# Where the compare "id equals node number" takes its node numbers from, in a four-layer graph network on one core

## The chip, the cores and the metric

The kernel runs as one program on one core of a Trainium2 chip. The metric is device time in microseconds (us); durations of single instructions are partly given in nanoseconds (ns). Engine names in the profile: PE is TensorE (PEld its weight loads), DVE is VectorE, ACT is ScalarE, POOL is GpSimd, SP is SyncE.

## The reference

There are 12,500 nodes with 32 features and 400,000 edges (`src`, `dst`, sorted by `dst`), 16 + 2 attributes per edge. Four graph layers follow each other, each with a residual and a layer norm:

```
x = layernorm(x + attention(x, src, dst))      # layer 0: exp(leaky(s_src[src] + s_dst[dst]) - max), segment sums
x = layernorm(x + flows(x, edges, attr_16))    # layer 1: MLP per edge in both directions, segment sums, MLP per node
x = layernorm(x + spline(x, edges, attr_2))    # layer 2: B-spline weights, segment sums over src
x = layernorm(x + sage(x, src, dst))           # layer 3: segment mean of x[src] over dst, dense, relu
```

Each layer reads node rows per edge (a gather) and adds edge rows per node (a segment sum).

## The kernel before, in words

Nodes are cut into 98 blocks of 128. Edges are handled in chunks of 512, as 4 columns (`TPC`) of 128 partitions. In a chunk that has been sorted, all edges belong to one block of nodes. A segment sum over a chunk is then four matmuls against a one-hot matrix. That matrix, `on` (128 edges by 4 by 128 nodes), is made by VectorE with one `tensor_tensor` compare in `by_edge` (L173): the node numbers 0 to 127, `iota_n` (bf16, in SBUF, repeated for the four columns), against the ids of the edges within their block, `rel` (bf16, in SBUF, repeated over 128).

The stages that matter here run one after the other. Each engine has its own instruction stream, and the engines signal each other through semaphores. `staggered` writes out the order of an engine's steps by hand: in each turn of the loop the steps run in the order of the list, each with a lag in chunks.

- **Ranking and placing** (784 chunks; code L449 to L634). For each edge its slot in the sorted order is worked out, and GpSimd's `put` (L498) writes the edge's record to that slot with four indirect DMAs per chunk, whose offsets it reads from `slot` in SBUF. VectorE's turn before is: `pick` (L612), `one_hots` (in 5 of 8 chunks the compare `ge` L574, which takes two SBUF inputs, then the two block one-hots L579, which take two SBUF inputs each), `turned` (L587), `place` (L618), `move_places` (L593, L597), `as_index` (L624, L627), `earlier` (L605). Records come in by `load` (L484), eight chunks ahead of their reuse.
- **Layer 0's sums** (stage `e`, 944 chunks; L899 to L1021). GpSimd's `fetch` (L930) gathers the source rows, TensorE reads node values through one-hots (L960), VectorE forms the logits (L988, L999, L1010), ScalarE the exponentials, VectorE weighs the rows (L993), makes `on_e` (L173), and adds the sum (L133) of what TensorE multiplied (L970).
- **Three collections** of 944 chunks each: `fb` and `pb` by `collect_by_feature` (L1294; eight buffers) and `xd` by `collect` (L1232; four buffers, bf16). Per chunk: ScalarE copies a column of indices (waits until the buffer is free again), GpSimd gathers the rows with one indirect DMA (L1309, L1247), TensorE multiplies with `on_...` (L1332, L1270), VectorE adds the result to the block's sums (L133, L1289) and makes the next `on_...` (L173).
- Stages `sb` and `sa` of layer 0 (L665 to L875) have the same kind of gather by GpSimd, but VectorE's long instructions there (L169, L863) take one input from PSUM.
- Layer 1's own flow stage calls `by_edge` too (L1488) and stays as it is.

Of the kernel before, what the change touches and what calls it, by code (L numbers as in the profile page):

```python
# [10 lines left out]
ALU = mybir.AluOpType  # L11
# [3 lines left out]
P = 128  # L15
# [3 lines left out]
NB = -(-N // P)  # L19
# [37 lines left out]
def build(nc, t):  # L57

    with ExitStack() as top:
# [67 lines left out]
        def cols(tensor, c, n):  # L127

            return tensor[:, bass.ds(c * n, n)]
# [38 lines left out]

            return nc.vector.tensor_scalar(out, rows, node_id[:, 0:1], None, ALU.is_equal)  # L169

        def by_edge(out, rel, c):

            return nc.vector.tensor_tensor(out, iota_n[:].unsqueeze(1).to_broadcast([P, TPC, P]),  # L173
                                           cols(rel, c, TPC).unsqueeze(2).to_broadcast([P, TPC, P]), ALU.is_equal)

        def split(dve, rest, parts, step, v):
# [40 lines left out]
        with ExitStack() as placing:  # L217
# [231 lines left out]
            with ExitStack() as ctx:  # L449
# [28 lines left out]
                with nc.Block() as block:  # L478
# [86 lines left out]
                    @block.vector  # L565
                    def _(dve):
                        dve.sem_inc(onT_ok, 2)
                        dve.sem_inc(places_ok, 2)
                        dve.sem_inc(masked_ok, 2)
                        dve.sem_inc(picked_ok, 2)  # L570

                        def one_hots(c, u, r):
                            if r in IN_TURNS:
                                dve.tensor_tensor(ge[:, r % RING, :].rearrange("k (i p) -> k i p", i=QUAD),  # L574
                                                  iota_n[0:NB + 1, :].unsqueeze(1).to_broadcast([NB + 1, QUAD, P]),
                                                  cell_from[:, bass.ds(index_of(u, r), QUAD)].unsqueeze(2)
                                                  .to_broadcast([NB + 1, QUAD, P]), ALU.is_ge)
                            for out, s in ((on_dst, 1), (on_src, 0)):
                                last = dve.tensor_tensor(out[:, r], iota8[:, :, 0:TPC], cols(blk2[:, s, :], c, TPC)  # L579
                                                         .unsqueeze(1).to_broadcast([P, NB, TPC]), ALU.is_equal)  # L580
                            last.then_inc(on_ok, 1)

                        def turned(c, u, r):
                            dve.wait_ge(spread_ok, c + 1)
                            went_on(dve, dve_went_on)
                            dve.wait_ge(looked, c + 1)
                            dve.tensor_scalar(onT[:, r % RING, :], ps_i[r % 2][0:NB, :], node_id[0:NB, 0:1], None,  # L587
                                              ALU.is_equal).then_inc(onT_ok, 1)

                        def move_places(c, u, r):  # L590
                            dve.wait_ge(U_ok, c + 1)
                            if r in IN_TURNS:
                                dve.tensor_reduce(shifts[:, r, :], ps_u[r % 2][:, XI:XI + 3 * QUAD].rearrange(  # L593
                                    "p (i w) -> p i w", w=3), AX, ALU.add)
                            went_on(dve, dve_went_on)
                            dve.wait_ge(places_ok, c + 2)
                            dve.tensor_tensor(places[0:NB, r], ps_u[r % 2][0:NB, 0:TPC * NB].rearrange(  # L597
                                "b (j k) -> b j k", j=TPC), places[0:NB, (r - 1) % DEEP, TPC - 1, :].unsqueeze(1)
                                .to_broadcast([NB, TPC, NB]), ALU.add).then_inc(places_ok, 1)

                        def earlier(c, u, r):
                            dve.wait_ge(same_ok, c + 3)
                            went_on(dve, dve_went_on)
                            dve.wait_ge(looked, c + 3)
                            dve.tensor_tensor(same[:, r % 2, :].rearrange("q (j p) -> q j p", j=TPC),  # L605
                                              ps_s[r % 2][:].rearrange("q (j p) -> q j p", j=TPC),
                                              upper[:].unsqueeze(1).to_broadcast([P, TPC, P]),
                                              ALU.mult).then_inc(masked_ok, 1)

                        def pick(c, u, r):  # L610
                            dve.wait_ge(looked, c + RING + 1)
                            dve.tensor_tensor(picked[:, r % 2], ps_l[r % 2][:, 0:TPC * NB].rearrange(  # L612
                                "p (j k) -> p j k", j=TPC), on_src[:, r].rearrange("p k j -> p j k"),
                                ALU.mult).then_inc(picked_ok, 1)

                        def place(c, u, r):
                            dve.wait_ge(picked_ok, c + 3)
                            dve.tensor_reduce(place_of[:, r, :], picked[:, r % 2], AX, ALU.add).then_inc(found, 1)  # L618

                        def as_index(c, u, r):  # L620
                            dve.wait_ge(found, c + 1)
                            went_on(dve, dve_went_on)
                            dve.wait_ge(rec_ok, c + 1)
                            dve.tensor_copy(slot[:, r, :], place_of[:, r, :]).then_inc(slot_ok, 1)  # L624
                            if r in IN_TURNS:
                                dve.wait_ge(places_ok, c + 3)
                                dve.scalar_tensor_tensor(out=idx_all[:, bass.ds(index_of(u, r), QUAD)], in0=shifts[:, r, :],  # L627
                                                         scalar=node_id[:, 0:1], in1=last_group[:].to_broadcast([P, QUAD]),
                                                         op0=ALU.add, op1=ALU.min)

                        staggered(dve, (5, pick), (0, one_hots), (1, turned), (5, place), (2, move_places), (5, as_index), (3, earlier),
                                  ring=DEEP)

            clear_semaphores()  # L634

# [264 lines left out]
        with ExitStack() as ctx:  # L900
# [7 lines left out]
            H = sbuf(ctx, "H_e", [P, RING, TPC, D + 1])  # L908
            ps_g = [psum(ctx, f"ps_g_e{k}", 512) for k in range(2)]
            ps_s = [psum(ctx, f"ps_s_e{k}", 512) for k in range(2)]  # L910
            rows_in, onT_in = sems(ctx, "e_rows", DEEP), sems(ctx, "e_onT", DEEP)
            names = ("e_idx", "e_got", "e_lin", "e_logit", "e_shift", "e_exp", "e_H", "e_on", "e_sum", "e_add", "e_tick")
            idx_ok, got, lin_ok, logit_ok, shift_ok, exp_ok, H_ok, on_ok, summed, added, tick = (sem(ctx, n) for n in names)
            with nc.Block() as block:
# [33 lines left out]

                @block.tensor
                def _(pe):  # L950
                    pe.sem_inc(summed, RING)

                    def read_nodes(c, u, r):
# [23 lines left out]
                def _(dve):  # L977
                    dve.memset(sums_T[:], 0.0)
                    dve.sem_inc(H_ok, DEEP)
                    dve.sem_inc(added, 2)  # L980
                    dve.sem_inc(shift_ok, 2)

                    def linear(c, u, r):
# [18 lines left out]
                    def by_edges(c, u, r):  # L1002
                        if reused(c, DEEP):
                            dve.wait_ge(summed, c - DEEP + RING + 1)
                        by_edge(on[:, r], dst_rel, c).then_inc(on_ok, 1)

                    def shift(c, u, r):
                        dve.wait_ge(logit_ok, c + 1)
# [223 lines left out]
        def collect(name, source, idx_table, rel, blk, width, dt, sums):  # L1232

            with ExitStack() as ctx:
                idx = sbuf(ctx, f"idx_{name}", [P, RING, 1], I32)
                rows = sbuf(ctx, f"rows_{name}", [P, RING, TPC, width], dt)
                on = sbuf(ctx, f"on_{name}", [P, RING, TPC, P], dt)
                ps_s = [psum(ctx, f"ps_s_{name}{k}", 512) for k in range(2)]
                rows_in = sems(ctx, f"{name}_in")
                on_ok, summed, added, idx_ok, tick = (sem(ctx, f"{name}_{n}") for n in ("on", "sum", "add", "idx", "tick"))  # L1240
                with nc.Block() as block:
# [18 lines left out]

                    @block.tensor
                    def _(pe):
                        pe.sem_inc(summed, RING)

                        def sum_up(c, u, r):
# [10 lines left out]
                    @block.vector  # L1276
                    def _(dve):
                        dve.sem_inc(added, 2)

                        def by_edges(c, u, r):  # L1280
                            dve.wait_ge(summed, c + 1)
                            by_edge(on[:, r], rel, c).then_inc(on_ok, 1)

                        def add(c, u, r):
                            load_blocks(dve, blk, c, r)
# [8 lines left out]
        def collect_by_feature(name, source, idx_table, rel, blk, width, sums, fresh=True):  # L1294

            with ExitStack() as ctx:
                idx = sbuf(ctx, f"idx_{name}", [P, DEEP, 1], I32)
                rows = sbuf(ctx, f"rows_{name}", [P, DEEP, TPC, width])
                on = sbuf(ctx, f"on_{name}", [P, DEEP, TPC, P])
                ps_s = [psum(ctx, f"ps_s_{name}{k}", 512) for k in range(2)]  # L1300
                rows_in = sems(ctx, f"{name}_in", DEEP)
                on_ok, summed, added, idx_ok, tick = (sem(ctx, f"{name}_{n}") for n in ("on", "sum", "add", "idx", "tick"))
                with nc.Block() as block:
# [18 lines left out]

                    @block.tensor
                    def _(pe):
                        pe.sem_inc(summed, DEEP)

                        def sum_up(c, u, r):
# [11 lines left out]
                    def _(dve):  # L1339
                        if fresh:  # L1340
                            dve.memset(sums[:], 0.0)
                        dve.sem_inc(added, 2)

                        def by_edges(c, u, r):
                            dve.wait_ge(summed, c + 1)
                            by_edge(on[:, r], rel, c).then_inc(on_ok, 1)

                        def add(c, u, r):
                            load_blocks(dve, blk, c, r)
# [695 lines left out]
```

## Time and profile before

| | |
|---|---|
| Time, median of 3 runs | 21968.16 us (21961.81 to 21981.75) |
| The profiled execution: its time | 21961.12 us |
| its span | 21959.4 us |
| VectorE busy | 14912.7 us (68%) |
| GpSimd busy | 10813.1 us (49%) |
| TensorE busy (matmul) | 18190.3 us (83%) |

No engine is busy throughout. Shares over the whole span are averages over some twenty stages with different limits, so the rows below are taken stage by stage. Busy time of GpSimd counts the indirect DMA instruction on the engine (making its descriptors), not the transfer. "issue" as the end of an idle stretch means that the profile shows nothing that the engine waited for.

### The profile page before, as it was taken

What the parts mean: (1) busy time and instruction counts of PE and PEld (TensorE: products, weight loads), DVE (VectorE), ACT (ScalarE), POOL (GpSimd) and SP (SyncE); (2) the same over time, 40 slices, a digit from 0 to 9 for tenths busy, and PEclk for the clock granted to TensorE, in tenths of its full rate; (3) what the DMA queues carried; (4) which work ended last, traced back from release to release, by engine and by line L of the source; (5) the groups of instructions that cost most, each with busy time, mean ns of one, the idle gap of its engine ahead of it and who ended that gap; (6) DMA issues with size and microseconds to landing.
All of it is one profiled execution on the core that took longest, in us unless ns stands there. A gap on an engine that the chain in (4) does not pass through costs nothing. (4 is left out here: it accounts for less than half of the span.)

```text
span 21959.4 us, 646255 instructions
## 1 busy us (share of the span) xinstructions
PE 18190.3 (83%) x170338; PEld 15607.1 (71%) x170339; DVE 14912.7 (68%) x35240; ACT 6064.6 (28%) x21497; POOL 10813.1 (49%) x12590
## 2 busy tenths in 40 slices
PE   9887877778888879888899998779999987778433
PEld 9777777766667767767777777667999986555322
DVE  7777777765459978865555555666888876656665
ACT  0111111113335532224433332113444431134211
POOL 0677777776656656610033334762222247700575
PEclk9655555555569999989999999998999999955555
DMA  3000000003356664444477775342333321312223
GB/s 121 20 24 24 24 24 24 24 23 86 89 109 170 170 127 125 124 106 183 183 221 229 229 228 155 102 88 61 84 84 85 84 68 49 48 59 84 73 70 57
DMA packets 2158238, 2163.01 MB, mean 99 GB/s; under 512 B 365594, under 2 KB 1863514, under 8 KB 2150490
## 3 DMA queue, kind: packets, MB, share of 16 engines
q1 hardware_dynamic: 1634906, 1330.94, 19.8%
q0 software_dynamic: 387328, 769.26, 15.6%
q10 hardware_dynamic: 135936, 61.93, 1.0%
q8 instruction: 39, 0.64, 0.0%
q14 instruction: 29, 0.24, 0.0%
HBM read 1330.55 MB, written 830.18 MB: 98 GB/s over the span
## 5 line engine op out<-in xcount | busy, mean ns | idle before, releaser
L498 POOL DMA_INDIRECT edges_a<-rec_s,slot x3136 | 3296.0, 1051 | 1590.6 <-issue 1579.0
L1411 POOL DMA_INDIRECT rows<-flow_src,idx x944 | 905.9, 960 | 3076.6 <-ACT idx L1421 3053.5
L557 PE MATMUL ps_l<-places,onT_s 98*128 98x98 f32 x6272 | 1932.6, 452 | 0.0
L1247 POOL DMA_INDIRECT rows_xd<-x_src,idx_xd x944 | 1015.9, 1076 | 1616.8 <-ACT idx_xd L1257 1405.9
L557 PEld LDWEIGHTS ps_l<-places,onT_s 98*128 98x128 f32 x6272 | 1723.0, 336 | 33.5 <-issue 0.2
L1742 PE MATMUL ps_v<-w_lo,U_lo 128*128 128x160 f32 x7552 | 1721.1, 310 | 0.0
L1744 PE MATMUL ps_v<-w_hi,U_hi 128*128 128x160 f32 x7552 | 1642.5, 299 | 0.0
L1497 DVE TENSOR_TENSOR pre<-ps_h,rows 128x512 f32<-128x512 f32 x944 | 652.8, 691 | 940.5 <-PE ps_h L1462 921.3
L930 POOL DMA_INDIRECT rows_e<-s_src_rows,idx_e x944 | 1010.2, 1070 | 548.3 <-issue 354.7
L836 PE MATMUL ps_s_sa<-ident,rows_sa 128*128 128x128 f32 x7552 | 1097.7, 289 | 198.2 <-DVE s_max L872 126.0
L612 DVE TENSOR_TENSOR picked<-ps_l,on_src_s 128x392 f32<-128x392 f32 x784 | 444.0, 566 | 1191.0 <-PE ps_l L559 1191.0
L1332 PE MATMUL ps_s_pb<-on_pb,rows_pb 128*32 128x128 f32 x7552 | 958.9, 273 | 339.7 <-DMA rows_pb<-spline_msgs,idx_pb 287.6
L1744 PEld LDWEIGHTS ps_v<-w_hi,U_hi 128*128 128x128 f32 x7552 | 1230.9, 190 | 0.0
L1332 PE MATMUL ps_s_fb<-on_fb,rows_fb 128*65 128x128 f32 x7552 | 980.2, 276 | 285.9 <-DMA rows_fb<-flow_back,idx_fb 225.3
L169 DVE TENSOR_SCALAR onT_sb<-ps_i_sb,node_id 128x512 bf16<-128x512 f32 x944 | 708.4, 750 | 743.8 <-PE ps_i_sb L163 734.8
L1270 PE MATMUL ps_s_xd<-rows_xd,on_xd 128*128 128x96 bf16 x3776 | 462.1, 273 | 905.3 <-DMA rows_xd<-x_src,idx_xd 835.6
L1742 PEld LDWEIGHTS ps_v<-w_lo,U_lo 128*128 128x128 f32 x7552 | 1205.0, 190 | 0.0
L799 POOL DMA_INDIRECT rows_sa<-s_src_rows,idx_sa x944 | 890.8, 944 | 627.8 <-ACT idx_sa L813 354.8
L548 PE MATMUL ps_same<-onT_sb 98*128 98x128 bf16 x3136 | 475.0, 306 | 854.5 <-ACT onT_sb L514 854.5
L695 POOL DMA_INDIRECT rec_sb<-edges_a,idx_sb x944 | 890.1, 943 | 580.6 <-issue 306.6
L836 PEld LDWEIGHTS ps_s_sa<-ident,rows_sa 128*128 128x128 f32 x7552 | 920.6, 191 | 357.6 <-DVE s_max L872 253.9
L970 PE MATMUL ps_s_e<-on_e,H_e 128*33 128x128 f32 x7552 | 1025.7, 280 | 158.7 <-DVE sums_T L133 127.1
(284 smaller groups left out, 48712.6 us busy)
## 6 DMA issues: line engine op xcount, KB each, us to landing
flow_src<-rows_fs SPq DMA_DIRECT2D x944, 256.0 KB
onT<-dst_one_hots SPq DMA_DIRECT2D x1888, 128.0 KB
flow_back<-H SPq DMA_DIRECT2D x944, 130.0 KB
dst_one_hots<-onT_sa SPq DMA_DIRECT2D x944, 128.0 KB
onT_e<-dst_one_hots SPq DMA_DIRECT2D x944, 128.0 KB
rec<-edges_a SPq DMA_DIRECT2D x1888, 64.0 KB
x_src<-rows_xs SPq DMA_DIRECT2D x944, 96.0 KB
s_src_rows<-rows_sb SPq DMA_DIRECT2D x944, 66.0 KB
```

Of the source, the lines that this page charges most:

```text
L498: pool.indirect_dma_start(rows_a, bass.IndirectOffsetOnAxis(ap=slot[:, r, j:j + 1], axis=0), rec[:, r, j, :], None).then_inc(scattered[r], 16)
L557: pe.matmul(ps_l[r % 2][:, j * NB:(j + 1) * NB], onT[:, r % RING, j * P:(j + 1) * P], before, start=True, stop=False)
L695: pool.indirect_dma_start(rec[:, r].rearrange("p j w -> p (j w)"), None, edges_a, bass.IndirectOffsetOnAxis(ap=idx[:, r, :], axis=0)).then ...
L799: pool.indirect_dma_start(rows[:, r].rearrange("p j w -> p (j w)"), None, s_src_rows, bass.IndirectOffsetOnAxis(ap=idx[:, r, :], axis=0)). ...
L836: last = pe.matmul(ps_s[r % 2][:, j * P:(j + 1) * P], rows[:, r, j, D:D + 1].to_broadcast([P, P]), ident[:], start=True, stop=True)
L930: pool.indirect_dma_start(rows[:, r].rearrange("p j w -> p (j w)"), None, s_src_rows, bass.IndirectOffsetOnAxis(ap=idx[:, r, :], axis=0)). ...
L970: last = pe.matmul(ps_s[r % 2][0:D + 1, 0:P], H[:, r % RING, j, :], on[:, r, j, :], start=j == 0, stop=j == TPC - 1)
L1247: pool.indirect_dma_start(rows[:, r].rearrange("p j w -> p (j w)"), None, source, bass.IndirectOffsetOnAxis(ap=idx[:, r, :], axis=0)).then ...
L1332: last = pe.matmul(ps_s[r % 2][0:width, 0:P], rows[:, r, j, :], on[:, r, j, :], start=j == 0, stop=j == TPC - 1)
L1411: pool.indirect_dma_start(rows[:, r, :], None, flow_src, bass.IndirectOffsetOnAxis(ap=idx[:, r, :], axis=0)).then_inc(rows_in[r], 16)
L1742: pe.matmul(o, U_lo[:, r % 2, j * P:(j + 1) * P], w_lo[:].rearrange("k a o -> k (a o)"), start=True, stop=False)
L1744: last = pe.matmul(o, U_hi[:, r % 2, :], w_hi[:, j, :, :].rearrange("k a o -> k (a o)"), start=False, stop=True)
```

## The change

`by_edge` gets an argument for the node numbers. In layer 0's sums and in the three collections, TensorE first writes the node numbers into a PSUM bank of its own (`number_nodes`: one matmul of the identity with `iota_n`), VectorE waits for that once, and every `by_edge` of these four stages reads that bank. In ranking, VectorE's `one_hots` is taken apart: the compare `ge` now comes ahead of `pick`, the `dst` one-hots behind `pick`, and the `src` one-hots behind `turned`.

```diff
+        def number_nodes(pe, out):
+            return pe.matmul(out[:, 0:P], identb[:], iota_n[:], start=True, stop=True)
-        def by_edge(out, rel, c):
-            return nc.vector.tensor_tensor(out, iota_n[:].unsqueeze(1).to_broadcast([P, TPC, P]),
+        def by_edge(out, rel, c, numbers=iota_n):
+            return nc.vector.tensor_tensor(out, numbers[:, 0:P].unsqueeze(1).to_broadcast([P, TPC, P]),
                                            cols(rel, c, TPC).unsqueeze(2).to_broadcast([P, TPC, P]), ALU.is_equal)
...
-                        def one_hots(c, u, r):
+                        def index_compares(c, u, r):
                             if r in IN_TURNS:
                                 dve.tensor_tensor(ge[...], iota_n[...], cell_from[...], ALU.is_ge)
-                            for out, s in ((on_dst, 1), (on_src, 0)):
-                                last = dve.tensor_tensor(out[:, r], iota8[...], cols(blk2[:, s, :], c, TPC)..., ALU.is_equal)
-                            last.then_inc(on_ok, 1)
+                        def one_hots(out, s, c, r):
+                            return dve.tensor_tensor(out[:, r], iota8[...], cols(blk2[:, s, :], c, TPC)..., ALU.is_equal)
+                        def dst_one_hots_of(c, u, r):
+                            one_hots(on_dst, 1, c, r)
+                        def src_one_hots_of(c, u, r):
+                            one_hots(on_src, 0, c, r).then_inc(on_ok, 1)
...
-                        staggered(dve, (5, pick), (0, one_hots), (1, turned), (5, place), (2, move_places), (5, as_index), (3, earlier),
-                                  ring=DEEP)
+                        staggered(dve, (0, index_compares), (5, pick), (0, dst_one_hots_of), (1, turned), (0, src_one_hots_of),
+                                  (5, place), (2, move_places), (5, as_index), (3, earlier), ring=DEEP)
...
             # in stage e, in collect and in collect_by_feature:
+                ps_n = psum(ctx, f"ps_n_{name}", 512)
+                numbered = sem(ctx, f"{name}_n")
+                        number_nodes(pe, ps_n).then_inc(numbered, 1)     # TensorE, first
+                        dve.wait_ge(numbered, 1)                         # VectorE, ahead of its loop
-                            by_edge(on[:, r], rel, c).then_inc(on_ok, 1)
+                            by_edge(on[:, r], rel, c, ps_n).then_inc(on_ok, 1)
```

In stage `e` the new wait of VectorE stands ahead of its first signals on `shift_ok`, for which TensorE's node reads wait.

## Rows read from the trace of the kernel before

**Rows 1.** The page: busy time, share of the span and instructions of each engine.

```profile
PE 18190.3 (83%) x170338; PEld 15607.1 (71%) x170339; DVE 14912.7 (68%) x35240; ACT 6064.6 (28%) x21497; POOL 10813.1 (49%) x12590
```

**Rows 2.** Windows, from:to, length, busy per engine: xd, pb, fb, e, ranking.

```profile
20500.00:21850.00 1350.00, 460.43 (x3764) 275.14 (x3764) 835.80 (x1884) 180.46 (x944) 1015.40 (x944) 0.50 0.31 69
17935.00:19220.00 1285.00, 953.14 (x7509) 755.24 (x7510) 861.64 (x1880) 179.87 (x944) 979.33 (x944) 0.99 0.24 48
13510.00:14767.00 1257.00, 974.06 (x7505) 802.51 (x7505) 855.51 (x1880) 179.87 (x944) 949.32 (x944) 0.99 0.42 100
7934.00:9475.00 1541.00, 1366.79 (x18844) 1115.21 (x18844) 1256.38 (x5656) 341.76 (x1886) 1010.18 (x944) 0.97 0.51 122
670.00:4928.00 4258.00, 3371.72 (x25377) 3237.46 (x25376) 3038.54 (x7718) 600.30 (x1559) 3296.03 (x3136) 0.50 0.10 24
```

**Rows 3.** Groups by line, shapes apart: GpSimd's indirect DMAs.

```profile
L498 POOL DMA_INDIRECT edges_a<-rec_s,slot x3136 | 3296.0, 1051 | 1590.6 <-issue 1579.0 <-DVE slot L624 11.3 <-ACT rec_s L508 0.3
...
L1247 POOL DMA_INDIRECT rows_xd<-x_src,idx_xd x944 | 1015.9, 1076 | 1616.8 <-ACT idx_xd L1257 1405.9 <-issue 210.9
L930 POOL DMA_INDIRECT rows_e<-s_src_rows,idx_e x944 | 1010.2, 1070 | 548.3 <-issue 354.7 <-ACT idx_e L940 193.6
...
L1309 POOL DMA_INDIRECT rows_pb<-spline_msgs,idx_pb x944 | 979.3, 1037 | 326.2 <-issue 219.6 <-ACT idx_pb L1319 106.6
...
L1309 POOL DMA_INDIRECT rows_fb<-flow_back,idx_fb x944 | 949.3, 1006 | 360.1 <-issue 254.1 <-ACT idx_fb L1319 105.9
...
L799 POOL DMA_INDIRECT rows_sa<-s_src_rows,idx_sa x944 | 890.8, 944 | 627.8 <-ACT idx_sa L813 354.8 <-issue 273.0
```

**Rows 4.** The same instructions, single lines: duration min/median/max in ns.

```profile
L799 POOL DMA_INDIRECT rows_sa<-s_src_rows,idx_sa x944: 938/943/959, 6413.4 to 7913.9; - x189
```

```profile
L1247 POOL DMA_INDIRECT rows_xd<-x_src,idx_xd x944: 940/947/1462, 20502.3 to 21849.6; - x189
```

```profile
L1309 POOL DMA_INDIRECT rows_fb<-flow_back,idx_fb x944: 942/947/1602, 13512.3 to 14764.3; - x189
L1309 POOL DMA_INDIRECT rows_pb<-spline_msgs,idx_pb x944: 940/945/13424, 17936.3 to 19216.8; - x189
```

```profile
L498 POOL DMA_INDIRECT edges_a<-rec_s,slot x3136: 954/959/2025, 674.1 to 4924.5; - x196
```

**Rows 5.** Timeline of stage xd (start us, duration us, engine, line).

```profile
20904.65 0.69 DVE L173 TENSOR_TENSOR on_xd<-iota_n,dst_rel 128x512 bf16<-128x512 bf16 x1
20904.85 1.30 POOL L1247 DMA_INDIRECT rows_xd<-x_src,idx_xd  x1 [0.30 <-ACT idx_xd L1257]
```

**Rows 6.** Timeline of ranking, one turn and the start of the next.

```profile
2501.04 0.68 DVE L574 TENSOR_TENSOR ge_s<-iota_n,cell_from 99x512 bf16<-99x512 bf16 x1
2501.28 1.82 POOL L498 DMA_INDIRECT edges_a<-rec_s,slot  x1 [0.30 <-issue]
2501.64 0.35 DVE L579 TENSOR_TENSOR on_dst_s<-iota,blk 128x392 bf16<-128x392 bf16 x1
...
2501.91 0.35 DVE L579 TENSOR_TENSOR on_src_s<-iota,blk 128x392 bf16<-128x392 bf16 x1
...
2504.07 0.68 DVE L605 TENSOR_TENSOR same_s<-ps_same,upper 128x512 bf16<-128x512 f32 x1
...
2504.67 0.96 POOL L498 DMA_INDIRECT edges_a<-rec_s,slot  x1 [0.30 <-issue]
```

**Rows 7.** Groups by line: VectorE instructions of 128x512, SBUF alone and with PSUM.

```profile
L169 DVE TENSOR_SCALAR onT_xs<-ps_i_xs,node_id 128x512 bf16<-128x512 f32 x944 | 708.4, 751 | 398.9 <-PE ps_i_xs L163 373.2
...
L1497 DVE TENSOR_TENSOR pre<-ps_h,rows 128x512 f32<-128x512 f32 x944 | 652.8, 691 | 940.5 <-PE ps_h L1462 921.3 <-issue 14.6 <-DMA rows<-flow_src,idx 4.4
...
L173 DVE TENSOR_TENSOR on_e<-iota_n,dst_rel 128x512 f32<-128x512 bf16 x944 | 644.8, 683 | 0.0
```

**Rows 8.** Waits in stage e: us in total, times, longest us.

```profile
DVE lin_e L988 <- PE ps_g_e L960: 187.9, 443, 1.3
...
DVE lin_e L988 <- DMA rows_e<-s_src_rows,idx_e: 54.4, 69, 2.5
...
PE ps_g_e L960 <- DMA onT_e<-dst_one_hots: 15.0, 1, 15.0
```

More of the change, by code:

```diff
@@ L577, in one_hots @@
                                                   .to_broadcast([NB + 1, QUAD, P]), ALU.is_ge)
-                            for out, s in ((on_dst, 1), (on_src, 0)):
-                                last = dve.tensor_tensor(out[:, r], iota8[:, :, 0:TPC], cols(blk2[:, s, :], c, TPC)
-                                                         .unsqueeze(1).to_broadcast([P, NB, TPC]), ALU.is_equal)
-                            last.then_inc(on_ok, 1)
+                        def one_hots(out, s, c, r):
+                            return dve.tensor_tensor(out[:, r], iota8[:, :, 0:TPC], cols(blk2[:, s, :], c, TPC)
+                                                     .unsqueeze(1).to_broadcast([P, NB, TPC]), ALU.is_equal)
+                        def dst_one_hots_of(c, u, r):
+                            one_hots(on_dst, 1, c, r)
+                        def src_one_hots_of(c, u, r):
+                            one_hots(on_src, 0, c, r).then_inc(on_ok, 1)
                         def turned(c, u, r):
@@ L910, in build @@
             ps_s = [psum(ctx, f"ps_s_e{k}", 512) for k in range(2)]
+            ps_n = psum(ctx, "ps_n_e", 512)
+            numbered = sem(ctx, "e_numbered")
             rows_in, onT_in = sems(ctx, "e_rows", DEEP), sems(ctx, "e_onT", DEEP)
@@ L1004, in by_edges @@
                             dve.wait_ge(summed, c - DEEP + RING + 1)
-                        by_edge(on[:, r], dst_rel, c).then_inc(on_ok, 1)
+                        by_edge(on[:, r], dst_rel, c, ps_n).then_inc(on_ok, 1)
                     def shift(c, u, r):
@@ L1262, in _ @@
                     def _(pe):
+                        number_nodes(pe, ps_n).then_inc(numbered, 1)
                         pe.sem_inc(summed, RING)
@@ L1278, in _ @@
                         dve.sem_inc(added, 2)
+                        dve.wait_ge(numbered, 1)
                         def by_edges(c, u, r):
                             dve.wait_ge(summed, c + 1)
-                            by_edge(on[:, r], rel, c).then_inc(on_ok, 1)
+                            by_edge(on[:, r], rel, c, ps_n).then_inc(on_ok, 1)
                         def add(c, u, r):
@@ L1300, in collect_by_feature @@
                 ps_s = [psum(ctx, f"ps_s_{name}{k}", 512) for k in range(2)]
+                ps_n = psum(ctx, f"ps_n_{name}", 512)
+                numbered = sem(ctx, f"{name}_n")
                 rows_in = sems(ctx, f"{name}_in", DEEP)
@@ L1324, in _ @@
                     def _(pe):
+                        number_nodes(pe, ps_n).then_inc(numbered, 1)
                         pe.sem_inc(summed, DEEP)
@@ L1342, in _ @@
                         dve.sem_inc(added, 2)
+                        dve.wait_ge(numbered, 1)
                         def by_edges(c, u, r):
                             dve.wait_ge(summed, c + 1)
-                            by_edge(on[:, r], rel, c).then_inc(on_ok, 1)
+                            by_edge(on[:, r], rel, c, ps_n).then_inc(on_ok, 1)
                         def add(c, u, r):
```

## The prediction, made before the changed kernel had run

> **What bounds the kernel now.** I began with the page's busy shares [rows 1]. No engine fills the span, and GpSimd, the engine that I end up caring about, is busy for only 49% of it. Such a share decides nothing, so I cut the span into the stages that the diff touches and read busy times there [rows 2]. The reader should set GpSimd's busy time against the length of each window. In ranking it is 3296.03 of 4258 us with 3136 instructions, so (4258 - 3296.03) / 3136 = 0.307 us lie idle per instruction. A single gap between two of these instructions is 0.30 us even where nothing is waited for ("[0.30 <-issue]" in the timeline of ranking [rows 6]). So GpSimd runs from one indirect DMA straight into the next for the whole of ranking, and only 11.3 us of its idle time go to a slot that came late [rows 3]. GpSimd sets the end of that stage. In the collections the gap per gather is (1257 - 949.32) / 944 = 0.326 us in fb, (1285 - 979.33) / 944 = 0.324 in pb, and (1350 - 1015.40) / 944 = 0.354 in xd: GpSimd again, with small waits on top. Stage e is different: 1541 / 944 = 1.632 us per chunk against 1.070 + 0.30 = 1.37 for GpSimd. There TensorE (1366.79 us) and VectorE (1256.38 us) pass work to and fro, and VectorE waits 187.9 us for TensorE's node reads and only 54.4 us for gathered rows [rows 2, 3, 8].
>
> So the question becomes what an indirect DMA costs on GpSimd. In stage sa all 944 take 938 to 959 ns [rows 4], although VectorE is at work beside them all the time with instructions that take one input from PSUM. In xd the median is 947 ns but the mean 1076 and the longest 1462; in ranking median 959, mean 1051, longest 2025 [rows 3, 4]. What the long ones have in common is in the timelines. In xd, a compare of two SBUF inputs runs from 20904.65 for 0.69 us, a gather starts 0.20 us into it and takes 1.30 us, so 0.35 us too long [rows 5]: it went on at about 20905.20, some 0.14 us before the compare's recorded end. In ranking a put starts at 2501.28, inside a run of three such compares (0.68, 0.35, 0.35; 2501.04 to 2502.26), and takes 1.82 instead of 0.96: it went on at 2502.14, 0.12 us before the end of the whole run [rows 6]. It did not slip in between the compares. So a compare with both inputs in SBUF holds up an indirect DMA that wants to begin its read of the offsets, and one with an input from PSUM does not.
>
> The Trainium skill, "SBUF — State Buffer", section "Who interferes with whom", has this rule: a VectorE instruction with two SBUF inputs contends with a GpSimd instruction that reads SBUF, and one with at most one SBUF input does not. By that rule the trace agrees (1.30 and 1.82 us against at most 0.959). The same section also notes that `tensor_tensor` was not seen to stall DMAs issued by GpSimd, and by that the change would give nothing; see the rivals.
>
> **The change part by part.** First, the collections. The by_edge compares lose their second SBUF input, and VectorE's add already takes one input from PSUM. Nothing is left that holds GpSimd up, so the mean should fall to the median.
> - xd: 1015.4 - 944 x 0.947 = 121 us of holding up. Not all is gained. This stage has four buffers only, and its gap shows (0.354 - 0.30) x 944 = 51 us of waits for a free buffer, each of them a late transfer. Four gathers in a row now take 4 x 0.13 = 0.5 us less, so a late transfer is covered by 0.5 us less. If some 70 of the 944 are late enough, that gives back 35 us (an estimate; 0 to 51 are possible). I take 90, bounds 70 and 121.
> - pb: 979.3 - 944 x 0.945 = 87 us, of which a single instruction of 13.424 us [rows 4] is 12.5 and will stay: 75 us. With eight buffers little is given back: 65, bounds 50 and 75.
> - fb: 949.3 - 944 x 0.947 = 55 us. I take 50, bounds 40 and 55.
>
> Second, stage e. Measured against the 943 ns of sa, the holding up is 1010.2 - 944 x 0.943 = 120 us, 107 without one long instruction like that of pb. But GpSimd has 0.26 us to spare per chunk, so almost none of it is on the path. What can come back is part of the 54.4 us for which VectorE waited for rows [rows 8]; many of these are late transfers. The `weigh` step (L993) keeps its two SBUF inputs. I take 15 us; the lower bound is below, with the price of the compare, the upper 107.
>
> Third, the price of a compare from PSUM. The trace of before has none. Near rows [rows 7]: 683 ns for the compare in SBUF, 691 for a tensor_tensor of the same size with one input from PSUM, 751 for a tensor_scalar from PSUM with a scalar per partition. The first of the two is the same operation with the same two kinds of source, so I take 691: 8 ns, 8 us in e at most. The far end is 751 - 683 = 68 ns. It would matter only in e, where the compare stands in VectorE's chain: 944 x 0.068 = 64 us lost. In the collections VectorE is busy for 0.89 to 0.91 us of 1.33 to 1.43 per chunk [rows 2] and has room. The Trainium skill, "VectorE: DVE Perf Modes", section on the TRN2 errata, gives a fixed 58 cycles per instruction for SBUF sources and 120 for PSUM; by that the compare would grow by 62 cycles at 0.96 GHz, an estimate of 65 ns or 61 us in e. The trace shows 8 ns for the neighbouring operation, and I go by the row.
>
> Fourth, ranking. Here the compares stay in SBUF and only their order changes. What counts is the length L of a run that holds GpSimd up, as seen by requests that come every T = 0.959 + 0.305 = 1.264 us. With random phase a run costs L x L / 2T. A run ends for GpSimd 0.12 us ahead of its recorded end [rows 6]. Before: 490 chunks with L = 1.10 and 294 with L = 0.50 give (490 x 1.21 + 294 x 0.25) / 2.53 = 263 us; measured are 3296.0 - 3136 x 0.959 = 289 us, so the model is good to 10%. After: 490 runs of 0.56 and 1568 of 0.23 give (490 x 0.314 + 1568 x 0.053) / 2.53 = 94, or 103 with the same 10%. That saves 186 us. Against it stands the phase. The new place of `ge` is right behind `earlier`, which here begins at 2504.07; the next instruction could start at about 2504.67, and exactly there a put starts [rows 6]. If both stay so locked, each `ge` costs 0.45 us, together 490 x 0.45 + 33 for the short ones = 253 us, and only 36 are saved. The phases will shift with the change, so I take a value between, 130 us, bounds 36 and 186. The rest of the move is free: VectorE is idle for 4258 - 3038.54 = 1219 us in ranking, 1.5 us per chunk [rows 2], and its turn has the wait for `pick` in it, which covers the 0.60 us of `ge`. If that cover is gone, `pick` and so the slots come later, and these had slack: only 11.3 us of GpSimd's idle time were for them [rows 3]. `turned` comes 0.87 us sooner behind `pick`, the `src` one-hots 0.06 later; TensorE asks for them a turn later.
>
> Fifth, what is added: four matmuls of 128x128 and four waits of VectorE, at the start of four stages. In e, TensorE's node reads are behind it, but they waited 15.0 us for their first one-hots [rows 8]. In the collections the first compare is behind it, while the first rows are still to be fetched (a gather alone takes 0.94 us, and then the transfer). I put it at nothing; uncovered it would be about 1 us each.
>
> Sum: 130 + 90 + 65 + 50 + 15 = 350 us. The profiled execution took 21961, so 21611; the median of the runs shown lies 7 us above it: 21618 us.
>
> **The rivals.**
> - *The next limit takes much of it.* In xd a ring of four, elsewhere late transfers, and in ranking the locked phase: 36 + 70 + 50 + 40 + 0 = 196 us, so 21772. For it speaks the coincidence at 2504.67; against it the collections' gaps, which are within 0.03 us of the bare one in fb and pb. Chance 0.12.
> - *It does not do what it says.* If descriptor making, not the read of the offsets, were held up, and by something other than the second SBUF input (the skill's note above), the gathers keep their means and the time stays at 21968. Against it: 959 ns at most in sa, beside a busy VectorE. Chance 0.04.
> - *The other side: the compare from PSUM gets expensive.* VectorE's chain in e pays in full. It decides once the extra reaches (350 - 15) / 944 = 0.35 us per compare, a compare of 1.04 us; then the time is 21970 and beyond it slower, e.g. 22060 with 0.45 us. Only an unseen collision of TensorE's writes and VectorE's reads in PSUM could do that; the row of 691 ns was taken beside matmuls that write to PSUM. Chance 0.03. With the milder 68 ns the forecast becomes 21675.
>
> **How the numbers follow.** The forecast's own case has 0.81, and the rivals 0.12, 0.04 and 0.03. A difference of 0.2% (44 us) is about what can be told from no change. Own case and first rival are faster: 0.93; same 0.04; slower 0.03. All bounds at their good end give 186 + 121 + 75 + 55 + 107 = 544, or 21424; all at the bad end 36 + 70 + 50 + 40 - 64 = 132, or 21836. That all fall together is unlikely, so the range is 21470 to 21780, which takes in the first rival.
>
> **What would show each step.** The means of the gathers in fb, pb and xd fall to 945 to 950 ns with no maximum above 1 us but the single long one; stages of about 1207, 1220 and 1260 us. Stage e stays at 1510 to 1545. The compare reads 685 to 695 ns; 750 would prove the far end. In ranking the put's mean falls from 1051 to about 1010 and its maximum from 2025 to about 1550; 1040 would mean that the phases locked badly. I am wrong if gathers beside a PSUM compare still stretch, or if xd keeps its length with idle time in place of holding up.

## The result, and the profile after

The changed kernel takes 21722.19 us (median of 4 runs, 21709.9 to 21726.86) against 21964.99 us for the kernel before in the same runs. The ratio is 0.9889, 95% interval 0.9872 to 0.9906, so it is 1.1% faster. The forecast was 21618 us with a range of 21470 to 21780: the sign and the range held, but only 0.7 of the gain of 350 us came.

The profiled execution has a span of 21707.9 us, 251.5 less than before. First the page's busy times, to be set beside [rows 1], then windows around the five stages (from:to, length, busy time of PE, PEld, DVE, ACT, POOL, then TensorE's granted clock, DMA share, GB/s), in the order of [rows 2].

```profile
PE 18169.8 (84%) x170342; PEld 15602.4 (72%) x170343; DVE 14904.4 (69%) x35240; ACT 6060.6 (28%) x21497; POOL 10423.9 (48%) x12590
```

```profile
20365.00:21600.00 1235.00, 459.32 (x3765) 274.83 (x3765) 833.56 (x1885) 180.19 (x944) 891.71 (x944) 0.50 0.36 75
17877.00:19082.00 1205.00, 947.03 (x7500) 755.82 (x7501) 857.83 (x1878) 179.85 (x944) 890.80 (x944) 0.99 0.26 51
13508.00:14710.00 1202.00, 969.23 (x7504) 800.59 (x7505) 853.25 (x1878) 179.89 (x944) 892.64 (x944) 1.00 0.44 104
7938.00:9470.00 1532.00, 1352.22 (x18841) 1107.44 (x18842) 1251.75 (x5651) 341.72 (x1886) 890.56 (x944) 0.98 0.54 123
670.00:4931.00 4261.00, 3371.54 (x25376) 3238.73 (x25375) 3035.73 (x7718) 600.37 (x1559) 3298.97 (x3136) 0.50 0.10 24
```

Read the length of each window against the one before. The three collections are shorter by 115 (xd), 80 (pb) and 55 us (fb), stage e by 9, and ranking is 3 us longer. That is 256 us in all, 250 of them in the collections; the span is 251.5 us shorter, so some 5 us were lost elsewhere. Ranking's part, the largest term of my sum, is missing.

The single lines of GpSimd's indirect DMAs (duration min/median/max in ns, first and last start) and the groups (busy us, mean ns | idle before, what ended it) show why:

```profile
L1263 POOL DMA_INDIRECT rows_xd<-x_src,idx_xd x944: 940/946/956, 20366.3 to 21598.4; - x189
...
L1329 POOL DMA_INDIRECT rows_fb<-flow_back,idx_fb x944: 940/946/963, 13510.1 to 14708.2; - x189
L1329 POOL DMA_INDIRECT rows_pb<-spline_msgs,idx_pb x944: 940/944/1029, 17878.8 to 19080.3; - x189
...
L502 POOL DMA_INDIRECT edges_a<-rec_s,slot x3136: 954/958/1791, 674.0 to 4927.7; - x196
```

```profile
L502 POOL DMA_INDIRECT edges_a<-rec_s,slot x3136 | 3299.0, 1052 | 1591.0 <-issue 1569.6 <-DVE slot L634 21.0 <-ACT rec_s L512 0.3
...
L942 POOL DMA_INDIRECT rows_e<-s_src_rows,idx_e x944 | 890.6, 943 | 658.1 <-issue 409.4 <-ACT idx_e L952 248.7
```

Against [rows 3, 4] the stretched gathers are gone: xd's longest fell from 1462 to 956 ns. In ranking the put's mean is 1052 ns where it was 1051. The new order cut the longest put from 2025 to 1791 ns, and that was all. In stage e, GpSimd gave up 120 us of busy time and took 110 us more of idle time.

The price of a compare from PSUM, in stage e:

```profile
L177 DVE TENSOR_TENSOR on_e<-ps_n_e,dst_rel 128x512 f32<-128x512 f32 x944 | 645.3, 684 | 0.0
```

It is 684 ns, where SBUF gave 683 [rows 7]. In xd the mean is 688 ns before and after.

And one turn of ranking in the timeline after (start us, duration us, engine):

```profile
2507.99 0.35 DVE L584 TENSOR_TENSOR on_dst_s<-iota,blk 128x392 bf16<-128x392 bf16 x1
2508.26 0.75 DVE L597 TENSOR_SCALAR onT_s<-ps_i,node_id 98x512 f32<-98x512 f32 x1
2508.32 1.79 POOL L502 DMA_INDIRECT edges_a<-rec_s,slot  x1 [0.30 <-issue]
...
2508.92 0.35 DVE L584 TENSOR_TENSOR on_src_s<-iota,blk 128x392 bf16<-128x392 bf16 x1
```

The put starts 0.06 us into `turned`, the onT_s compare with its tensor from PSUM, and takes 0.83 us too long. It goes on at 2509.15, which is 0.12 us before the end of the src one-hots. So it was shut out not only while the src one-hots ran but from 0.6 us before they began, during an instruction which by my account holds nobody up.

The first gather of pb changed as well. Before and after in the timeline:

```profile
17936.26 13.42 POOL L1309 DMA_INDIRECT rows_pb<-spline_msgs,idx_pb  x1 [24.06 <-ACT idx_pb L1319]
17937.73 10.51 DVE L1341 MEMSET msgs_T<- 32x12544 f32 x1 [5.43 <-issue]
17948.17 1.81 DVE L173 TENSOR_TENSOR on_pb<-iota_n,src_rel 128x512 f32<-128x512 bf16 x3
```

```profile
17878.80 1.03 POOL L1329 DMA_INDIRECT rows_pb<-spline_msgs,idx_pb  x1 [24.07 <-ACT idx_pb L1339]
```

The same memset of 10.51 us stands in the profile after, 1.47 us behind the start of that gather as before. Only the compares behind it read their numbers from PSUM now, and the gather takes 1.03 us in place of 13.42. Before, it went on at 17936.26 + 13.42 - 1.03 = 17948.65, and the first of the three compares ends at 17948.79.

### The profile page after: what moved, and what is told of

The parts are those of the page before. It is cut to its first block and busy times, and to the rows that moved or that the text cites. A ratio compares the mean times of both kernels' runs of the same rounds, so it can differ in the third digit from the quotient of the medians.

```text
span 21707.9 us, 646169 instructions
## 1 busy us (share of the span) xinstructions
PE 18169.8 (84%) x170342; PEld 15602.4 (72%) x170343; DVE 14904.4 (69%) x35240; ACT 6060.6 (28%) x21497; POOL 10423.9 (48%) x12590
## 5 line engine op out<-in xcount | busy, mean ns | idle before, releaser
L502 POOL DMA_INDIRECT edges_a<-rec_s,slot x3136 | 3299.0, 1052 | 1591.0 <-issue 1569.6
L1263 POOL DMA_INDIRECT rows_xd<-x_src,idx_xd x944 | 891.7, 945 | 1626.3 <-ACT idx_xd L1273 1554.4
L942 POOL DMA_INDIRECT rows_e<-s_src_rows,idx_e x944 | 890.6, 943 | 658.1 <-issue 409.4
L512 ACT CAST rec_s<-rel 128x8 f32 (+1 forms) x784 | 155.3, 198 | 3580.6 <-DMA rec_s<-in_edge_rec 3580.6
L169 DVE TENSOR_SCALAR onT_fs<-ps_i_fs,node_id 128x512 bf16<-128x512 f32 x944 | 708.8, 751 | 647.5 <-PE ps_i_fs L163 647.5
```

The lines of the kernel that those rows point to most:

```text
L502: pool.indirect_dma_start(rows_a, bass.IndirectOffsetOnAxis(ap=slot[:, r, j:j + 1], axis=0), rec[:, r, j, :], None).then_inc(scattered[r], 16)
L942: pool.indirect_dma_start(rows[:, r].rearrange("p j w -> p (j w)"), None, s_src_rows, bass.IndirectOffsetOnAxis(ap=idx[:, r, :], axis=0)). ...
L1263: pool.indirect_dma_start(rows[:, r].rearrange("p j w -> p (j w)"), None, source, bass.IndirectOffsetOnAxis(ap=idx[:, r, :], axis=0)).then ...
```

## Counting who is held, and during what

For the experiments I counted this over the whole of ranking, from the start and duration of every put and every VectorE instruction. Where one time is given below, the kernel ran once; 15 times of the kernel before spread over 38 us, so there the argument rests on the counts. "Held" is a put over 0.03 us longer than the undisturbed 0.958 us, and "held time" is the sum of what they take too long. For the kernel before, the held time is 290 us: 255.6 us of it by puts that start during `ge`, let go at the end of the src one-hots. For the changed kernel it is 295 us: 262.5 us by puts that start during `turned`. Of the 478 puts that start there, 452 are held. The records of VectorE's instructions overlap a little, so a put near a border can be counted on either side. Counting from each recorded start to the next changes most starts in the table below by under a fifth, single ones by a third, but no zero. Only 3 puts start during `ge`, because the engines' phases leave it free.

## The experiments

**e1_numbers_only**: the changed kernel with ranking's old order.

```diff
-  staggered(dve, (0, index_compares), (5, pick), (0, dst_one_hots_of), (1, turned), (0, src_one_hots_of), (5, place), ...
+  staggered(dve, (5, pick), (0, index_compares), (0, dst_one_hots_of), (0, src_one_hots_of), (1, turned), (5, place), ...
```

> The changed kernel with ranking's old order of steps (pick, ge, dst and src one-hots, turned). Theory A (the whole gain comes from the gathers of the collections and of layer 0's sums, which no compare holds up any more): about 250 us under the kernel before, so near 21715; put mean in ranking 1.051 us as before. Rival B (the new order in ranking did save something, and something else took it back): 21760 or more.

Measured: 21713.21 us, ratio to before 0.9884 (0.9869 to 0.9899); put mean 1.051 us, held time 293 us. Theory A holds: the PSUM numbers alone give the whole gain.

**e2_order_only**: the changed kernel with `by_edge` reading `iota_n` in SBUF again.

```diff
-  by_edge(on[:, r], dst_rel, c, ps_n).then_inc(on_ok, 1)
+  by_edge(on[:, r], dst_rel, c).then_inc(on_ok, 1)
```

> The changed kernel with the node numbers of every compare in SBUF again, so only ranking's new order is left. Theory A: within 10 us of the kernel before; GpSimd is held up in ranking for about 290 us, by requests that come during the onT_s compare and are let go at the end of the src one-hots. Rival B: 40 us or more under the kernel before.

Measured: 21967.82 us, ratio 1.0003 (0.9994 to 1.0012). Held time is 282 us, 253 of it by puts that start during onT_s. The new order alone is worth nothing that can be measured, and the reason is the one expected.

**e3_src_behind_place**: the src one-hots go from behind `turned` to behind `place`.

```diff
-  ..., (5, pick), (0, dst_one_hots_of), (1, turned), (0, src_one_hots_of), (5, place), ...
+  ..., (5, pick), (0, dst_one_hots_of), (1, turned), (5, place), (0, src_one_hots_of), ...
```

> The changed kernel with the src one-hots moved from behind turned to behind place, whose reduce reads its tensor from SBUF. Theory C (a compare with two SBUF inputs shuts GpSimd out from the moment the instruction ahead of it starts, where that instruction takes no tensor from SBUF, as turned does; behind one that reads SBUF it shuts it out only while it runs): put mean falls from 1.052 to about 0.98, held time from 295 to 60 to 100 us, the kernel about 200 us under the changed one (21520). Rival D (the phases between the engines are locked so that a put always meets the compares, wherever they stand): held time stays at 200 us or more and the time within 60 us of the changed kernel's.

Measured: 21532.63 us, ratio 0.9804 (0.9791 to 0.9818), 190 us under the changed kernel. The put's mean is 995 ns, held time 115 us, and GpSimd waits 64.3 us for late slots. No put is held during onT_s (592 starts) and none during place (122 starts). About 100 us of what is left comes from `ge`, which puts now meet (330 starts). So rival D is out: where the compares stand does matter. Theory C's number came out well, but the next runs show that its reason was wrong.

**e4_ge_behind_turned**: as e3, with `ge` right behind `turned`.

```diff
+  staggered(dve, (5, pick), (0, dst_one_hots_of), (1, turned), (0, index_compares), (5, place), (0, src_one_hots_of), ...
```

> As e3_src_behind_place, but with ge moved from the start of the turn to right behind turned. Theory C: in the 490 turns with a ge, a put that starts during onT_s is held until the end of ge, up to 1.2 us too long; held time 250 us or more. Theory E (it is a property of the block one-hots, bf16 at two elements per cycle, and ge does not take the lock early): puts that start during onT_s are not held, and held time stays near that of e3_src_behind_place.

Measured: 21437.31 us, one time, and held time 22.8 us. Of 388 puts that start during onT_s with `ge` next, none is held. Theory C falls: a compare with two SBUF inputs behind `turned` does not always take hold early. `ge` itself is now met mostly in its last moments (92 starts, 8 held), which is why held time is far under the 115 us that theory E expected.

**e6_turned_then_dst**: the dst one-hots stand behind `turned`, with no other two-input compare close ahead.

```diff
+  staggered(dve, (0, index_compares), (5, pick), (1, turned), (0, dst_one_hots_of), (5, place), (0, src_one_hots_of), ...
```

> The changed kernel with the order ge, pick, turned, dst one-hots, place, src one-hots: the block one-hots behind turned have no other two-input compare close ahead of turned. Theory C2 (block one-hots right behind turned shut GpSimd out from turned's start on): puts that start during onT_s are held until the end of the dst one-hots; held time over 200 us, time near 21720. Theory G (what is held on to is the lock of the dst one-hots ahead of turned, across turned to the src one-hots): nothing is held during onT_s, held time under 130 us, time near 21530.

Measured: 21651.62 us, held time 227 us. Of 289 puts that start during onT_s, 278 are held, until the end of the dst one-hots. Theory G (a lock kept from the one-hots ahead) is out. The time is lower than C2 said; fewer puts meet the place (289 starts against 478).

**e7_turned_reads_sbuf**: `turned` reads node_id as a tensor from SBUF.

```diff
-  dve.tensor_scalar(onT[:, r % RING, :], ps_i[r % 2][0:NB, :], node_id[0:NB, 0:1], None, ALU.is_equal)
+  dve.tensor_tensor(onT[:, r % RING, :], ps_i[r % 2][0:NB, :], node_id[0:NB, 0:1].to_broadcast([NB, CE]), ALU.is_equal)
```

> The changed kernel in its own order, but turned (the onT_s compare) takes node_id as a tensor from SBUF, repeated over the columns, in place of a scalar per partition, so that it reads one tensor from SBUF and one from PSUM. Theory C2 (the early hold needs an instruction ahead that takes no tensor from SBUF): no put is held during onT_s; held time under 120 us; time near 21540 or below. Theory H (what stands ahead does not matter, only that the src one-hots are next): as the changed kernel, held time near 295 us, 21720.

Measured: 21688.81 us, held time 271 us, 460 of 492 held during onT_s (which itself takes 684 ns here, 746 in the others). C2's condition, that nothing ahead reads a tensor from SBUF, is refuted.

**e8_src_numbers_f32**: the src one-hots compare with f32 numbers in SBUF.

```diff
+  iota4f = sbuf(placing, "iota4f", [P, NB, TPC])          # f32, a copy of whole8[:, :, 0:TPC]
-  dve.tensor_tensor(out[:, r], iota8[:, :, 0:TPC], ...
+  dve.tensor_tensor(out[:, r], iota4f[:] if s == 0 else iota8[:, :, 0:TPC], ...
```

> The changed kernel in its own order, but the src one-hots compare with block numbers kept in SBUF as f32, so that they run at one element per cycle (about 565 ns in place of 353). Theory E2 (the early hold belongs to compares at two elements per cycle, which is why ge behind turned showed none): puts that start during onT_s are not held, held time under 180 us. Theory C (any two-input compare behind turned holds early; ge was an exception for another reason): held time of 350 us or more, time near 21780.

Measured: 21801.53 us, held time 388 us, 413 of 435 held during onT_s, now for up to 1.0 us since the src one-hots take 556 ns. That these compares are faster than others (353 ns before) is not the condition either: E2 is out. A compare of 0.20 us more makes the kernel about 80 us slower, beside 93 us more of held time.

**e10_turned_128_partitions**: what still set `turned` apart from `pick`, `place` and `earlier` was its 98 partitions. Here it works on all 128.

```diff
-  onT = sbuf(ctx, "onT_s", [NB, RING, CE])
+  onT = sbuf(ctx, "onT_s", [P, RING, CE])
-  dve.tensor_scalar(onT[:, r % RING, :], ps_i[r % 2][0:NB, :], node_id[0:NB, 0:1], None, ALU.is_equal)
+  dve.tensor_scalar(onT[:, r % RING, :], ps_i[r % 2][:], node_id[:, 0:1], None, ALU.is_equal)
   # its readers take onT[0:NB, ...]
```

> The changed kernel in its own order, but turned (the onT_s compare) works on all 128 partitions instead of 98, as the src one-hots behind it do; the 30 extra rows are not used. Theory P (the early hold comes from the one-hots needing partitions that the instruction ahead leaves out): no put is held during onT_s, held time near 60 to 110 us, time near 21530. Rival: nothing changes, held time near 295 us, 21720.

Measured: 21530.73 us, 190 us under the changed kernel, with the order of steps untouched. Held time is 119 us. Of 578 puts that start during onT_s with the src one-hots next, none is held. The timeline shows such a put:

```profile
2503.06 0.74 DVE L597 TENSOR_SCALAR onT_s<-ps_i,node_id 128x512 f32<-128x512 f32 x1
2503.63 0.96 POOL L502 DMA_INDIRECT edges_a<-rec_s,slot  x1 [0.31 <-issue]
2503.72 0.35 DVE L584 TENSOR_TENSOR on_src_s<-iota,blk 128x392 bf16<-128x392 bf16 x1
```

It starts 0.57 us into `turned`, 0.09 us before the one-hots, and takes its 0.96 us. With 98 partitions a put at this point was held. Of the 119 us that are left, about 104 come from `ge`, which puts now meet.

**e11_wait_before_src**: one more wait, already met, between `turned` and the src one-hots.

```diff
+  dve.wait_ge(onT_ok, c + 1)
   one_hots(on_src, 0, c, r).then_inc(on_ok, 1)
```

> The changed kernel with one more wait of VectorE between turned and the src one-hots, on a value of onT_ok that is reached before turned starts, so that nothing is waited for. Theory W (the one-hots take hold of GpSimd's read when they are handed over behind a running instruction, and a wait in between keeps them back): puts that start during onT_s are held for less, or only from later in onT_s; held time under 150 us. Rival: nothing changes, near 295 us.

Measured: 21712.88 us, held time 297 us, 481 of 511 held. Such a wait changes nothing.

**e12_src_behind_move_places**: the src one-hots behind another 98-partition instruction, the add L607.

```diff
-  ..., (1, turned), (0, src_one_hots_of), (5, place), (2, move_places), ...
+  ..., (1, turned), (5, place), (2, move_places), (0, src_one_hots_of), ...
```

> The changed kernel with the src one-hots behind move_places, whose last instruction (L607) adds on 98 partitions, one input from PSUM and one from SBUF. Theory P: puts that start during places are held until the end of the src one-hots (up to 0.7 us); held time 150 us or more. Rival (only turned, which compares with the ids from PSUM, has this effect): none held during places, held time near 115 us as in e3_src_behind_place, 21530.

Measured: 21640.74 us, held time 223 us. Of 354 puts that start during places, 326 are held until the src one-hots end. None of the 624 that start during onT_s is, now that a reduce follows it. One of them in the timeline:

```profile
2506.11 0.56 DVE L607 TENSOR_TENSOR places<-ps_u,places 98x392 f32<-98x392 f32 x1
2506.32 1.46 POOL L502 DMA_INDIRECT edges_a<-rec_s,slot  x1 [0.30 <-issue]
2506.58 0.36 DVE L584 TENSOR_TENSOR on_src_s<-iota,blk 128x392 bf16<-128x392 bf16 x1
```

The put takes 0.50 us too long and goes on at 2506.82, again 0.12 us before the end of the one-hots. Theory P is borne out from both sides, for this pair of widths.

**e9_best_timed**: the kernel of e4 once more, timed.

> The kernel of e4_ge_behind_turned once more, now timed: ge behind turned, src one-hots behind place. 21437 us was its one time; about 285 us under the changed kernel, ratio to the kernel before 0.976, held time in ranking about 23 us.

Measured: 21446.01 us (21440.93 to 21449.33), ratio to before 0.9758 (0.9745 to 0.9771). This beats both kernels, by 276 us the changed one.

The put's mean is 966 ns, 21 us are held, and waits for a slot grow to 96.6 us. From first to last start of a put ranking takes 4657.1 - 674.4 = 3982.7 us; 3136 x (0.958 + 0.30) would be 3945. So some 38 us at most are left to win here by order.

The counts side by side, worked out from the timelines (partitions in brackets; puts or gathers that start in the first instruction):

```
kernel                       during           next           starts  held
changed                      onT_s (98)       on_src (128)      478   452
e6_turned_then_dst           onT_s (98)       on_dst (128)      289   278
e7_turned_reads_sbuf         onT_s (98)       on_src (128)      492   460
e8_src_numbers_f32           onT_s (98)       on_src (128)      435   413
e11_wait_before_src          onT_s (98)       on_src (128)      511   481
e12_src_behind_move_places   places (98)      on_src (128)      354   326
e10_turned_128_partitions    onT_s (128)      on_src (128)      578     0
e3_src_behind_place          place_of (128)   on_src (128)      122     0
changed                      picked (128)     on_dst (128)      336     0
changed                      same_s (128)     ge_s (99)         483     0
e4_ge_behind_turned          onT_s (98)       ge_s (99)         388     0
before, stage pb             msgs_T (32)      on_pb (128)       127     2
before, stage fb             flow_sums (65)   on_fb (128)        86     2
```

## Why the prediction was right, and where it was not

- **What bounds the stages.** Right. The gap between indirect DMAs stays at 0.3 us and GpSimd's idle time for a late slot is 21.0 us in ranking.
- **The collections.** Right in mechanism and nearly in size. xd gave 115 us where I took 90: the four buffers gave back almost nothing (its gap is (1235 - 891.71) / 944 = 0.364 us, 0.354 before), so the 35 us that I took off were some 6 (121 - 115). fb gave 55 (50). pb gave 80, more than its bound of 75, and the reason is a part that I had wrong: the single gather of 13.424 us [rows 4] "will stay", I wrote, and it went. It had been held by the compare behind the memset (the lines above): with the numbers in PSUM, e1_numbers_only, it takes 1.03 us too, and with the numbers in SBUF, e2_order_only, 13.43. Stage e shows the same, 13.42 us before and 0.94 after. Layer 1's flow stage, whose compares stay in SBUF, keeps a first gather of 13.30 us ahead of a memset on 65 partitions in both kernels. Part of the 12.5 us comes back as a wait: the ninth gather of pb starts 15.6 us after the first, where before it started 24.4 us after it, so 9 us are gained by then.
- **Stage e.** 9 us where I took 15: GpSimd was not on its path, and TensorE and VectorE still pass work to and fro. That VectorE's wait for rows did not shrink shows in the waits (us, times, longest), against [rows 8]:

```profile
DVE lin_e L1002 <- DMA rows_e<-s_src_rows,idx_e: 58.4, 78, 2.6
```

- **The price of a compare from PSUM.** 1 ns against the 8 that I allowed for. By the same, the far end of 68 ns, and the 65 ns estimated from the Trainium skill's cycle counts ("VectorE: DVE Perf Modes", section on the TRN2 errata), have no support here.
- **Ranking, the step that failed.** "After: 490 runs of 0.56 and 1568 of 0.23" was the sentence, and 130 us the term; it measured -3 us. The src one-hots do not hold GpSimd up for 0.23 us but for the 0.66 us of `turned` as well. With 0.66 + 0.23 = 0.89 us my own formula gives 784 x 0.89 x 0.89 / 2.53 = 245 us for them alone, and nearly all of what parting the compares could save is gone. I had assumed that a compare takes GpSimd's read only while it runs. In ranking the trace of before could not show otherwise, since there the one-hots stood behind `ge` or `pick`. But the long first gathers of pb and e were in it: they were kept waiting from before the memset until the first compare behind it was nearly over. e3, e10 and e4 gave back 190, 190 and 285 us once no 128-partition one-hots followed a 98-partition instruction.
- **The locked phase** of my first rival did occur, but the other way round: 483 puts started just ahead of `ge`, 3 in it. It cost nothing there. The 21772 us of that rival are 50 us above the result and my own 21618 are 104 below, so in size the truth lay nearer to that rival, though by another mechanism.
- **The rival from the Trainium skill's note** ("SBUF — State Buffer", section "Who interferes with whom") that `tensor_tensor` was not seen to stall GpSimd's DMAs is refuted here for indirect ones: gathers fell from 1076 to 945 ns in the mean by nothing but the source of one input. What the Trainium skill says in the same section of two SBUF inputs against a GpSimd instruction that reads SBUF agrees with the means of all four stages. The hold that begins before the compare is shown by this case's runs alone.

Two things stay open. Why an instruction on 98 partitions opens the early hold is not shown, only that it does. The widths don't make a simple rule. 98 ahead of 99 holds nobody, and the adds of 0.28 us on 32 or 65 partitions ahead of 128 hold almost nobody (4 of 213). Yet the memsets on 32, 33 and 65 partitions had a gather held that had started 1.4 to 1.6 us before them. What sets these adds apart from the memsets, no run tells. And a copy of the block numbers in PSUM for ranking was not tried; ranking already holds eight PSUM tiles.

## What to carry to other kernels

Read the mean against the median of GpSimd's indirect DMAs. Here a difference between the two was time lost to VectorE compares with two SBUF inputs, and it counted nearly in full where GpSimd ran without a break. A single very long indirect DMA at the start of a stage can be the same thing. Give such an instruction one input from PSUM, which cost nothing here. Where that can't be done, look at what stands directly ahead of it as well as at its own length, for it may hold GpSimd up from the start of the instruction ahead.

## What the hardware showed that was not expected

- A compare of 128 partitions with two SBUF inputs behind an instruction of 98 partitions kept GpSimd's put out almost from the start of the latter: 2410 of 2559 puts in six kernels. Counted from the recorded start of the instruction ahead to that of the compare, none of the 109 puts in its first 0.05 us is held, and 2622 of the 2629 later ones are. With 128 partitions ahead, none of 1036.
- A held indirect DMA goes on 0.11 to 0.13 us before the recorded end of the last compare, by the median in every kernel of ranking.
- In e8_src_numbers_f32 TensorE was granted 1.00 of its 2.4 GHz throughout ranking and about 0.50 (1.2 GHz) in the others, yet its busy time in the same window hardly differed (3325 us for 25030 matmuls, 3372 us for 25377 before [rows 2]) and the stage was the longest of all. GpSimd set its end:

```profile
670.00:4928.00 4258.00, 3325.27 (x25030) 3195.56 (x25030) 3149.60 (x7605) 591.79 (x1537) 3318.12 (x3065) 1.00 0.09 24
```
